# A row scatter at the end of a kernel, cut into two column halves, with the wait for its landing moved from GpSimd to SyncE

## The chip, the core and the metric

The kernel runs on one core of one Trainium2 chip. The metric is device time in microseconds (us) of one execution. The kernel before was executed three times beside this study, with a median of 418.2 us; one more execution was recorded by the profiler. The core's engines are TensorE (PE in the profile, its weight loads PEld), VectorE (DVE), ScalarE (ACT), GpSimd (POOL) and SyncE (SP). Each runs its own queue of instructions; semaphores tie them together.

## The reference

There are 2048 tokens of 512 columns. The first stage adds to each token the result of a gated product with one of four experts, picked by the token's id; the second stage is a feed-forward block whose activations are rounded to 8 bits and whose weights are rounded to -1, 0 and 1, with a Walsh-Hadamard transform ahead of the last product:

```
x = x + tanh(g_xattn[0]) * xattn(layernorm(x), ids, ctx, ctx, ctx)
x = x + tanh(g_ffn[0]) * ffn(layernorm(x), w_gate, w_up, w_down)
ffn(x) = h_bitlinear(silu(bitlinear(x, w_gate)) * bitlinear(x, w_up), w_down)
bitlinear(x, w) = act_quant(x) @ weight_quant(w).T
h_bitlinear(x, w) = act_quant(fwht(x)) @ weight_quant(w).T
```

What matters here is the last line: for each token, the rounded 2048 values times the down weights give 512 columns, which are scaled by a factor per token and added to the token's own 512 columns. The sum is the output.

## The kernel before

**Tiles.** The tokens are sorted by expert at the start (`order`, one number per partition and tile: the row of `x` that stands there), gathered with indirect DMAs into `xs`, and kept as 16 tiles of 128 tokens (NT = 16). At the end of each tile its 128 rows go back to their places in `out` with one indirect DMA, the scatter. The feed-forward stage runs over the 16 tiles as a software pipeline, and after the last of them a function `drain` on each compute engine finishes the four tiles that are still under way. They are called Z, A, B and C there (tiles 12 to 15).

**The last steps of a tile.** TensorE multiplies the rounded and transposed values by the down weights: 16 matmuls of 128 rows by 512 columns that add up in one PSUM bank (`down_product_int`, L597). VectorE scales the bank by `out_s`, adds the tile's rows of `xs` and writes the sum to `res` (`finish`, L1332, semaphore `res_set`). GpSimd waits for `res_set` and issues the scatter (L413 to L416). Two buffers of `res` take turns, so GpSimd then waits until the scatter of the tile before has landed (`stored`, L418) and raises `res_free` (L419), for which `finish` of a later tile waits (L1331).

**The last tile.** Tile C is transposed on TensorE with an identity (L695) and copied out of PSUM by VectorE and ScalarE in turn (L1442, L949), each copy giving four of the 16 blocks. Its down product (L679 to L686) waits for these copies one after the other and adds up in `ps_down_last`, which is bank 0:

```
for m in range(NQ):
    pe.wait_ge((yT_dve_set, yT_act_set)[m % 2], m // 2 + 1)
    for g in range(4):
        block_ = (m + 2) % NQ * 4 + g
        last = nc.tensor.matmul(ps_down_last[:, :], yT_end[:, m, g, :],
                                wq[:, 2, block_ * D:(block_ + 1) * D],
                                start=(m == 0 and g == 0), stop=(m == 3 and g == 3))
last.then_inc(down_done, NQ)
```

`finish(C, c, ps_down_last)` (L1445) and the last scatter follow. The order of all this is written out by hand.

**The end.** GpSimd's last two instructions of its own are waits: for all scatters out of the even buffer (L424) and out of the odd one (L425). Behind them comes what every engine's queue ends with, recorded under L77: a DRAIN, and a semaphore count by which the engines meet. GpSimd collects the counts of the other four engines and then lets all of them go. SyncE's own queue ends with the transposing DMAs of tile B (L302 and L303) and its DRAIN.

**The start.** `order` is made by VectorE (L1026, semaphore `order_set`), and GpSimd's first gather waits for it (L310). VectorE goes on with small instructions on tables (L1032 to L1073) and then waits for the first gather (L1123).

Of the kernel before, what the change touches and what calls it, by code (L numbers as in the profile page):

```python
# [20 lines left out]
I32 = mybir.dt.int32  # L21
# [5 lines left out]
P = 128  # L27
T = 2048
# [26 lines left out]
def ds(i, n=1):  # L55
    return bass.ds(i, n)
# [19 lines left out]
def gated_moe_bitnet_kernel(nc, x, ids, ctxt, wgate, wup, wdown, gates, consts, out):  # L76
    with ExitStack() as persistent:  # L77
        def sb(name, shape, dt, stack=persistent):
            return stack.enter_context(nc.sbuf_tensor(name, shape, dt))
# [10 lines left out]
        xs = sb("xs", [P, NT, D], F32)  # L90
        wq = sb("wq", [P, 3, DC * F], BF16)
        order = sb("order", [P, NT], I32)
        gate_in = sb("gate_in", [P, 2], F32)
        tanh_g = sb("tanh_g", [P, 2], F32)
        wabs = sb("wabs", [P, 4], F32)
# [106 lines left out]
        end_had = (ps_had, ps_up[0])  # L202
        first_h, first_xT = (ps_h, bank[4]), (ps_xT, bank[5])
        first_gate, first_up = (bank[7], bank[4]), (bank[5], bank[6])
        ps_down_last, ps_yT = bank[0], (bank[2], bank[5], bank[3], bank[4])


        in_ids, in_small, in_gate = sem("in_ids"), sem("in_small"), sem("in_gate")
# [31 lines left out]
        yT_done, yT_dve_set, yT_act_set = sem("yT_done"), sem("yT_dve_set"), sem("yT_act_set")  # L240
        yqT_set = [sem(f"yqT_set{m}") for m in range(NQ)]
        stored = [sem("stored0"), sem("stored1")]
        res_free = sem("res_free")

        block = persistent.enter_context(nc.Block())

# [2 lines left out]
        @block.sync  # L249
        def _(sp):  # L250
            sp.dma_start(idt[:, :], ids).then_inc(in_ids, 16)
            sp.dma_start(cst[:, 0:C_RANK], consts[:, 0:C_RANK]).then_inc(in_rank, 16)
            sp.dma_start(cst[:, C_RANK:C_N], consts[:, C_RANK:C_N]).then_inc(in_small, 16)
            sp.dma_start(gate_in[:, :], gates).then_inc(in_gate, 16)
            for e in range(E):
                if e == E - 1:
                    sp.wait_ge(gathered[1], 16)
                sp.dma_start(stage[:, e, :], ctxt[:, e, :]).then_inc(in_slot[e], 16)

            for w in range(3):  # L260
                for c in range(4):
                    if w == 0:
                        sp.wait_ge(ct_lo_set, c + 1)
                        sp.wait_ge(h_done, FIRST)
                    else:
                        sp.wait_ge(wround_set, 4 * (w - 1) + c + 1)
                    sp.dma_start(stage[:, c, :], W_DRAM[w][:, c, :]).then_inc(in_slot[c], 16)

            sp.wait_ge(wround_set, 9)

            def turn_x(t):
                sp.wait_ge(xq_set, t + 1)
                if t >= 1:
                    sp.wait_ge(gate_done, NQ * (t - 1) + 1)
                if t >= 2:
                    sp.wait_ge(up_done, NQ * (t - 1))
                sp.dma_start_transpose(xqT[:, t % 2, :, :], xq[:, t % 2, :]).then_inc(xqT_set, 16)

            def turn_y(t, m):
                if t == NT - 2:  # L280
                    sp.wait_ge((yq_end_set, yq_end_act)[m // 2], m % 2 + 1)
                else:
                    sp.wait_ge(yq_set, t * NQ + (m + 1))
                if t >= 1:
                    sp.wait_ge(down_done, (t - 1) * NQ + (m + 1))
                sp.dma_start_transpose(yqT[:, m, :, :], yq[:, t % 2, 512 * m:512 * (m + 1)]).then_inc(yqT_set[m], 16)

            turn_x(0)
            for t in range(NT + 1):
                if t == 3:  # L290
                    turn_x(4)
                if t >= 4:
                    turn_y(t - 4, 3)
                if t >= 3:
                    turn_y(t - 3, 0)
                    turn_y(t - 3, 1)
                if t != 3 and t + 1 < NT:
                    turn_x(t + 1)
                if t >= 3:
                    turn_y(t - 3, 2)  # L300
            turn_y(NT - 3, 3)
            for m in range(NQ):  # L302
                turn_y(NT - 2, m)  # L303

        @block.gpsimd
        def _(pool):
# [68 lines left out]
            def ffn_factors(t):  # L375
# [3 lines left out]
                if t >= 2:  # L379
# [2 lines left out]
                nc.gpsimd.tensor_scalar(up_s[:, t:t + 1], xamax[:, b:b + 1], up_c[:, :], 1.0, ALU.mult,  # L382
                                        ALU.mult).then_inc(factors_set, 1)

            def half_sum(t):

                b = t % 2
                pool.wait_ge(mixed_set, t + 1)
                pool.dma_start(mixed[:, b, 0, :, :], mixed[:, b, 2, :, :], accum_op=ALU.add).then_inc(sum_done, 16)
# [14 lines left out]
            for t in range(NT + 4):  # L404
                if 3 <= t < NT:
                    y_int_scale(t - 3)
                if 2 <= t and t + 1 < NT:
                    ffn_factors(t + 1)
                    if t >= 4:
                        x_int_scale(t + 1)  # L410
                if t >= 4:
                    r = t - 4
                    pool.wait_ge(res_set, r + 1)  # L413
                    pool.indirect_dma_start(out=out, in_=res[:, r % 2, :], in_offset=None,  # L414
                                            out_offset=bass.IndirectOffsetOnAxis(ap=order[:, r:r + 1], axis=0),
                                            bounds_check=T - 1).then_inc(stored[r % 2], 16)  # L416
                    if r >= 1:
                        pool.wait_ge(stored[(r - 1) % 2], 16 * ((r - 1) // 2 + 1))  # L418
                        pool.nop().then_inc(res_free, 1)  # L419
                if 1 <= t < NT:  # L420
                    half_sum(t - 1)
                if 3 <= t and t + 2 < NT:
                    n = ffn_scale(t + 2, n)
            pool.wait_ge(stored[0], 16 * (NT // 2))  # L424
            pool.wait_ge(stored[1], 16 * (NT // 2))  # L425

        @block.tensor
        def _(pe):
# [205 lines left out]
            def drain():  # L634

                Z, A, B, C = NT - 4, NT - 3, NT - 2, NT - 1

                def mix(n):
                    if n >= 2:
                        pe.wait_ge(mT_set, B * NQ + n - 1)  # L640
                    mix_transposes(B, B % 2, n)

                def had_b(n):
                    pe.wait_ge(y_set, B * NQ + n - 1)
                    hadamard(B, n, end_had[n % 2])

                mix(0)
                mix(1)
                down_product_int(Z, Z % 2, 1)
                had_b(0)  # L650
                down_product_int(Z, Z % 2, 2)
                had_b(1)
                mix(2)
                mix(3)
                down_product_int(Z, Z % 2, 3)
                had_b(2)
                had_b(3)
                pe.wait_ge(res_set, A - 1)
                down_product_int(A, A % 2, 0)
                for n in range(2):  # L660
                    pe.wait_ge(mT_set, B * NQ + n + 3)
                    last_transposes(n)
                for n in range(NQ):
                    pe.wait_ge(y_set, B * NQ + n + 3)
                    hadamard(C, n, end_had[n % 2])
                    if n < 2:
                        last_transposes(n + 2)
                for m in range(1, NQ):
                    down_product_int(A, A % 2, m)
                pe.wait_ge(res_set, B - 1)  # L670
                down_product_int(B, B % 2, 0)
                down_product_int(B, B % 2, 1)
                y_transposes(0)
                y_transposes(1)
                down_product_int(B, B % 2, 2)
                y_transposes(2)
                down_product_int(B, B % 2, 3)
                y_transposes(3)
                for m in range(NQ):  # L679
                    pe.wait_ge((yT_dve_set, yT_act_set)[m % 2], m // 2 + 1)  # L680
                    for g in range(4):
                        block_ = (m + 2) % NQ * 4 + g
                        last = nc.tensor.matmul(ps_down_last[:, :], yT_end[:, m, g, :],  # L683
                                                wq[:, 2, block_ * D:(block_ + 1) * D],
                                                start=(m == 0 and g == 0), stop=(m == 3 and g == 3))
                last.then_inc(down_done, NQ)  # L686

            def y_transposes(m):

# [275 lines left out]
        def _(dve):  # L965
# [63 lines left out]
            row0 = cst[:, C_ROW:C_ROW + NT]  # L1029
            places = cst[:, C_TOK:C_TOK + NT]  # L1030
            part = cst[:, C_PART:C_PART + 1]
            firsts = excl[:, :].rearrange("p (e t) -> p e t", e=E)[:, :, 0]  # L1032
            st.did(nc.vector.tensor_copy(start[:, 0:E], firsts))
            st.did(nc.vector.memset(start[:, E:E + 1], float(T)))
# [290 lines left out]
                dve.wait_ge(yamax_set, t + 1)  # L1325
                nc.vector.reciprocal(yrec[:, b:b + 1], yamax[:, b:b + 1]).then_inc(yrec_set, 1)

            def finish(t, b, bank_=None):

                dve.wait_ge(down_done, t * NQ + NQ)  # L1330
                dve.wait_ge(res_free, t + 1)  # L1331
                stt(res[:, b, :], (ps_down[b] if bank_ is None else bank_)[:, :], out_s[:, ds(t)], rows(t), ALU.mult, ALU.add).then_inc(res_set, 1)  # L1332

            def body(t, b, s, gu=True, bf=True, ym=True, rnd=True, fin=True, ln=True, ln2=True):

# [67 lines left out]
            def drain():  # L1403
# [38 lines left out]
                    nc.vector.tensor_copy(yT_end[:, m, :, :].rearrange("p g t -> p (g t)"),  # L1442
                                          ps_yT[m][:, :]).then_inc(yT_dve_set, 1)
                finish(B, B % 2)
                finish(C, c, ps_down_last)  # L1445

            def flags(t):
                return dict(gu=t < NT, bf=1 <= t <= NT, ym=2 <= t < NT, rnd=3 <= t, fin=4 <= t,
# [89 lines left out]
```

## Time and profile before

| | us |
|---|---|
| three executions | 417.37, 418.2, 419.02 |
| their median | 418.2 |
| the profiled execution, first to last instruction (its span) | 418.4 |
| TensorE busy in it | 389.5 |
| VectorE busy | 365.7 |
| ScalarE busy | 291.3 |
| GpSimd busy | 175.1 |

The profile gives no time of the profiled execution other than its span. A busy time counts compute instructions and the making of indirect DMAs, and not the instructions that a sequencer handles by itself (waits, DRAINs). In a view such an engine name carries a q (POOLq). A row of the timeline has the start in us from the span's start, the length, the engine, the line of the program, the operation, what it writes and reads, and in brackets how long the engine was idle before it and what ended that.

### The profile page before, as it was taken

To read this page: it belongs to the slowest core of one execution; us is meant where nothing else is said; L and a number is where in the kernel's file an instruction comes from. 1 tells how busy PE (TensorE), PEld (TensorE's weight loads), DVE (VectorE), ACT (ScalarE), POOL (GpSimd) and SP (SyncE) were. 2 spreads that over 40 slices of the span, in tenths; PEclk is the share of its full clock that TensorE was granted. 3 is DMA by queue.
4 is the path that set the end of the run, shared out by engine and by line. 5 is a ranking of instruction groups with operands and counts; after the bars stand their busy time and mean duration, and the time that the engine had idled before them with its cause. 6 is when DMAs were issued, how large, how long until landed. Compare 5 with 4: busy or idle time off the path is not lost.

```text
span 418.4 us, 7390 instructions
## 1 busy us (share of the span) xinstructions
PE 389.5 (93%) x2199; PEld 270.4 (65%) x2199; DVE 365.7 (87%) x653; ACT 291.3 (70%) x450; POOL 175.1 (42%) x207
## 2 busy tenths in 40 slices
PE   2798999999999989989999999999999999999881
PEld 1356888888887564756666666666666666667740
DVE  6777587779888889999999999999999999998970
ACT  3546686587875243668788788788788788877950
POOL 0665510114124111053576576576576576522021
PEclk9999999999999999999999999999999999999996
DMA  7749574065000000237266246256246246245241
GB/s 273 238 133 419 177 236 169 1 208 194 2 15 0 13 14 13 52 64 101 54 98 126 56 94 126 56 94 126 57 93 125 59 92 125 64 91 113 55 97 50
DMA packets 48968, 43.66 MB, mean 104 GB/s; under 512 B 42672, under 2 KB 42800, under 8 KB 46896
## 3 DMA queue, kind: packets, MB, share of 16 engines
q1 hardware_dynamic: 44224, 27.11, 24.1%
q0 software_dynamic: 4720, 16.26, 16.9%
q8 instruction: 13, 0.21, 0.2%
q14 instruction: 11, 0.09, 0.1%
HBM read 21.33 MB, written 4.19 MB: 61 GB/s over the span
## 4 chain that ended last, share of the span: by engine, by line
PE 80%; DVE 8%; DMA 4%; issue 3%; ACT 3%; POOL 1%; SPq 0%; DVEq 0%; POOLq 0%; ACTq 0%
PE bank L469 21%; PE bank L590 12%; PE bank L597 11%; PE bank L566 11%; PE bank L573 11%; PE bank L431 9%; PE bank L481 1%; DMA xs<-x_dram,order 1%; DVE prod L1205 1%; DMA yqT<-yq 1%; DVE ct_lo L986 1%; PE bank L534 1%; DMA xqT<-xq 1%; PE bank L683 1%; DVE scratch L1014 1%
## 5 line engine op out<-in xcount | busy, mean ns | idle before, releaser
L590 PEld LDWEIGHTS bank<-cst,mT 128*128 128x128 f32 x512 | 66.5, 191 | 12.9 <-issue 2.1
L590 PE MATMUL bank<-cst,mT 128*128 128x128 f32 x512 | 67.7, 276 | 3.4 <-ACT mT L850 3.4
L597 PE MATMUL bank<-wq,yqT 128*128 128x512 bf16 x240 | 61.3, 379 | 1.4 <-DMA yqT<-yq 1.4
L566 PE MATMUL bank<-wq,xqT 128*128 128x512 bf16 x240 | 61.6, 379 | 0.0
L573 PE MATMUL bank<-wq,xqT 128*128 128x512 bf16 x240 | 61.6, 379 | 0.0
L850 ACT ACTIVATE mT<-bank 128x512 f32<-128x512 f32 x64 | 37.6, 592 | 17.9 <-PE bank L431 17.9
L414 POOL DMA_INDIRECT out_dram<-res,order x16 | 19.5, 1218 | 71.0 <-DVE res L1332 69.2
L838 ACT ACTIVATE y<-y,yqs 128x512 int8<-128x512 f32 x56 | 40.2, 718 | 11.8 <-POOL yqs L372 11.8
L855 ACT ACTIVATE y<-bank 128x512 f32<-128x512 f32 x64 | 37.6, 589 | 9.8 <-PE bank L590 9.6
L875 ACT ACTIVATE sg<-bank,gate_s 128x512 f32<-128x512 f32 x60 | 41.0, 684 | 4.1 <-PE bank L566 3.9
L1205 DVE TENSOR_TENSOR prod<-bank,sg 128x512 f32<-128x512 f32 x64 | 43.4, 677 | 0.6 <-ACT sg L875 0.5
L573 PEld LDWEIGHTS bank<-wq,xqT 128*128 128x128 bf16 x240 | 23.5, 98 | 28.3
L431 PE MATMUL bank<-cst,mixed 128*128 128x128 f32 x256 | 38.0, 273 | 0.5 <-DVE mixed L1224 0.5
L431 PEld LDWEIGHTS bank<-cst,mixed 128*128 128x128 f32 x256 | 31.4, 141 | 10.6 <-issue 0.7
L1311 DVE TENSOR_REDUCE ymax_part<-y 128x1 f32<-128x1024 f32 x30 | 36.3, 1212 | 2.1 <-ACT y L855 1.0
L1232 DVE TENSOR_TENSOR mixed<-prod 128x1024 f32<-128x1024 f32 x32 | 37.8, 1219 | 0.1
L370 POOL TENSOR_SCALAR out_s<-yamax,down_c 128x1 f32<-128x1 f32 x13 | 29.7, 2282 | 19.2 <-DVE yamax L1322 19.2
L1232 DVE TENSOR_TENSOR prod<-bfly 128x1024 f32<-128x1024 f32 x30 | 36.0, 1211 | 0.0
L843 ACT ACTIVATE yq<-y 128x512 bf16<-128x512 int8 x56 | 35.3, 630 | 0.6
L1232 DVE TENSOR_TENSOR bfly<-prod 128x1024 f32<-128x1024 f32 x30 | 35.3, 1217 | 0.0
L597 PEld LDWEIGHTS bank<-wq,yqT 128*128 128x128 bf16 x240 | 23.1, 98 | 17.9 <-DMA yqT<-yq 1.5
L322 POOL TENSOR_SCALAR item_var<-item_mv 128x1 f32<-128x1 f32 x19 | 6.2, 325 | 66.8 <-DVE item_mv L1090 66.6
(158 smaller groups left out, 823.6 us busy)
## 6 DMA issues: line engine op xcount, KB each, us to landing
mixed<-mixed POOLq DMA_DIRECT2D x15, 512.0 KB, 5.6
stage<-ctx_dram SPq DMA_DIRECT2D x4, 1024.0 KB, 8.5
stage<-wgate_dram SPq DMA_DIRECT2D x4, 1024.0 KB, 8.6
stage<-wup_dram SPq DMA_DIRECT2D x4, 1024.0 KB, 4.7
stage<-wdown_dram SPq DMA_DIRECT2D x4, 1024.0 KB, 5.0
yqT<-yq SPq DMA_TRANSPOSE x60, 2.5
cst<-consts_dram SPq DMA_DIRECT2D x1, 274.0 KB, 3.0
xs<-x_dram,order POOLq DMA_INDIRECT x16, 3.8
```

The source lines that it names most:

```text
L431: last = nc.tensor.transpose(bank_[:, c * P:(c + 1) * P], src(c), ident)
L469: last = nc.tensor.matmul(bank_[:, :], l[:, cols], r[:, ds(e * DC + c), :], start=(c == 0 and n == 0), stop=(c == DC - 1 and n == 2))
L566: last = nc.tensor.matmul(ps_gate[:, :], xqT[:, b, c, :], wq[:, 0, c * F + 512 * n:c * F + 512 * (n + 1)], start=(c == 0), stop=(c == DC - 1))
L573: last = nc.tensor.matmul(ps_up[n % 2][:, :], xqT[:, b, c, :], wq[:, 1, c * F + 512 * n:c * F + 512 * (n + 1)], start=(c == 0), stop=(c == ...
L590: last = nc.tensor.matmul(bank_[:, c * P:(c + 1) * P], mT[:, n % 2, c, :], had, start=True, stop=True)
L597: last = nc.tensor.matmul(ps_down[b][:, :], yqT[:, m, g, :], wq[:, 2, block_ * D:(block_ + 1) * D], start=(m == 0 and g == 0), stop=(m == ...
L838: nc.scalar.activation(y8[:, m % 2, :], y[:, b, 512 * m:512 * (m + 1)], ACT.Copy, scale=yqs[:, b:b + 1]).then_inc(yround_set, 1)
L850: nc.scalar.activation(mT[:, n % 2, :, :].rearrange("p c m -> p (c m)"), ps_mT[n % 2][:, :], ACT.Copy).then_inc(mT_set, 1)
L855: nc.scalar.activation(y[:, b, 512 * n:512 * (n + 1)], bank_[:, :], ACT.Copy).then_inc(y_set, 1)
L875: nc.scalar.activation(sg[:, n % 2, :], ps_gate[:, :], ACT.Silu, scale=gate_s[:, b:b + 1]).then_inc(sg_set, 1)
L1205: tt(prod[:, b, 4 * n:4 * n + 4, :].rearrange("p c m -> p (c m)"), up[n % 2][:, :], sg[:, n % 2, :], ALU.mult).then_inc(prod_set, 1)
L1232: return tt(dst[:, :, half], src[:, :, 0], src[:, :, 1], ALU.subtract if half else ALU.add)
```

## The change

The down product of tile C runs twice over the same 16 blocks, each time for 256 of the 512 columns, into bank 0 and then bank 1, and raises `down_done` after each half. VectorE scales and adds each half by itself. GpSimd issues two scatters of 128 rows by 256 columns in place of one; `out` is viewed as 4096 half rows, so VectorE makes two more lists of row numbers, `end_rows` (2 * order and 2 * order + 1), at the start. SyncE takes over the two waits for the landings, behind its last transposes, and GpSimd's queue has nothing left between the last scatter and the DRAIN.

```
+        end_rows = sb("end_rows", [P, 2], I32)
...
-        ps_down_last, ps_yT = bank[0], (bank[2], bank[5], bank[3], bank[4])
+        ps_down_last, ps_yT = (bank[0], bank[1]), (bank[2], bank[5], bank[3], bank[4])
...
             for m in range(NQ):
                 turn_y(NT - 2, m)
+            sp.wait_ge(stored[0], 16 * (NT // 2))
+            sp.wait_ge(stored[1], 16 * (NT // 2 + 1))
...
+            def store_last(half):
+
+                pool.wait_ge(end_rows_set, 1)
+                pool.wait_ge(res_set, NT + half)
+                pool.indirect_dma_start(out=out.rearrange("t (h n) -> (t h) n", h=2),
+                                        in_=res[:, (NT - 1) % 2, D // 2 * half:D // 2 * (half + 1)], in_offset=None,
+                                        out_offset=bass.IndirectOffsetOnAxis(ap=end_rows[:, half:half + 1], axis=0),
+                                        bounds_check=2 * T - 1).then_inc(stored[(NT - 1) % 2], 16)
...
                 if t >= 4:
                     r = t - 4
-                    pool.wait_ge(res_set, r + 1)
-                    pool.indirect_dma_start(out=out, in_=res[:, r % 2, :], in_offset=None,
-                                            out_offset=bass.IndirectOffsetOnAxis(ap=order[:, r:r + 1], axis=0),
-                                            bounds_check=T - 1).then_inc(stored[r % 2], 16)
-                    if r >= 1:
+                    if r == NT - 1:
+                        store_last(0)
+                        store_last(1)
+                    else:
+                        store(r)
+                    if 1 <= r < NT - 1:
                         pool.wait_ge(stored[(r - 1) % 2], 16 * ((r - 1) // 2 + 1))
                         pool.nop().then_inc(res_free, 1)
...
-            pool.wait_ge(stored[0], 16 * (NT // 2))
-            pool.wait_ge(stored[1], 16 * (NT // 2))
...
+                for half in range(2):
+                    for m in range(NQ):
+                        if half == 0:
+                            pe.wait_ge((yT_dve_set, yT_act_set)[m % 2], m // 2 + 1)
+                        for g in range(4):
+                            first = ((m + 2) % NQ * 4 + g) * D + D // 2 * half
+                            last = nc.tensor.matmul(ps_down_last[half][:, 0:D // 2], yT_end[:, m, g, :],
+                                                    wq[:, 2, first:first + D // 2],
+                                                    start=(m == 0 and g == 0), stop=(m == 3 and g == 3))
+                    last.then_inc(down_done, NQ)
...
+            dve.wait_ge(order_set, 1)
+            ts(end_rows[:, 0:1], order[:, NT - 1:NT], 2.0, None, ALU.mult)
+            ts(end_rows[:, 1:2], order[:, NT - 1:NT], 2.0, 1.0, ALU.mult, ALU.add).then_inc(end_rows_set, 1)
...
-                finish(C, c, ps_down_last)
+                dve.wait_ge(res_free, C + 1)
+                for half in range(2):
+                    cols = slice(D // 2 * half, D // 2 * (half + 1))
+                    dve.wait_ge(down_done, (C + 1 + half) * NQ)
+                    stt(res[:, c, cols], ps_down_last[half][:, 0:D // 2], out_s[:, C:C + 1], xs[:, C, cols],
+                        ALU.mult, ALU.add).then_inc(res_set, 1)
```

The function `store` holds the four lines that stood in the loop. The first wait of the new lines on VectorE stands right behind the instruction that makes `order`.

## Rows read from the trace of the kernel before

**Rows 1.** The page: the span, busy times, and the chain that ended last by engine.
```profile
span 418.4 us, 7390 instructions
PE 389.5 (93%) x2199; PEld 270.4 (65%) x2199; DVE 365.7 (87%) x653; ACT 291.3 (70%) x450; POOL 175.1 (42%) x207
PE 80%; DVE 8%; DMA 4%; issue 3%; ACT 3%; POOL 1%; SPq 0%; DVEq 0%; POOLq 0%; ACTq 0%
```

**Rows 2.** The end of the chain that ended last: start us, us, what.
```profile
406.30 3.47 PE bank L683 x16
409.76 0.03 issue
409.79 0.76 DVE res L1332
410.55 0.02 issue
410.58 0.03 POOLq L414
...
411.34 0.98 POOL out_dram L414
```

**Rows 3.** Line L77: duration ns min/median/max, first and last start us.
```profile
L77 POOLq EVENT_SEMAPHORE  x2: 17/17/17, 418.2 to 418.3; - x2
L77 SPq DRAIN  x1: 379/379/379, 402.7 to 402.7; - x1
L77 POOLq DRAIN  x1: 3907/3907/3907, 414.3 to 414.3; - x1
```

**Rows 4.** Line L425, GpSimd's last own wait, columns as in rows 3.
```profile
L425 POOLq EVENT_SEMAPHORE  x1: 17/17/17, 414.0 to 414.0; - x1
```

**Rows 5.** Line L414 from 411 us to the end: the last scatter's landing.
```profile
DMA to landing us min/median/max: 2.7/2.7/2.7
```

**Rows 6.** Two windows: busy time of PE, PEld, DVE, ACT, POOL; clock, DMA share, GB/s.
```profile
412.00:414.10 2.10, 0.00 (x0) 0.00 (x0) 0.00 (x0) 0.00 (x0) 0.32 (x1) 0.50 0.31 125
414.10:418.40 4.30, 0.00 (x0) 0.00 (x0) 0.00 (x0) 0.00 (x0) 0.00 (x0) 0.50 0.00 0
```

**Rows 7.** The timeline of the end: last transposes, last product, ScalarE's last copy, GpSimd.
```profile
405.91 0.39 PE L695 MATMUL bank<-ident_bf,yq 128*128 128x128 bf16 x4
406.13 3.62 PE L683 MATMUL bank<-wq,yT_end 128*128 128x512 bf16 x16
406.33 0.60 ACT L949 ACTIVATE yT_end<-bank 128x512 bf16<-128x512 f32 x1 [1.58 <-PE bank L695]
407.66 0.98 POOL L414 DMA_INDIRECT out_dram<-res,order  x1 [1.78 <-DMA out_dram<-res,order]
```

**Rows 8.** L683 and L695 by themselves: duration ns min/median/max.
```profile
L683 PEld LDWEIGHTS bank<-wq,yT_end x16: 98/98/98, 406.1 to 409.2; 128*128 128x128 bf16 x16
L683 PE MATMUL bank<-wq,yT_end x16: 379/379/379, 406.1 to 409.4; 128*128 128x512 bf16 x16
L695 PE MATMUL bank<-ident_bf,yq x16: 219/219/219, 403.5 to 406.1; 128*128 128x128 bf16 x16
```

**Rows 9.** VectorE's timeline at the start, around the new instructions' place.
```profile
9.50 0.17 DVE L1026 SCALAR_TENSOR_TENSOR order<-order_part 128x16 int32<-128x16 f32 x1
10.35 0.24 DVE L1042 SCALAR_TENSOR_TENSOR tile_e<-cst,start,tile_e 128x16 f32<-128x16 f32 x1
15.92 0.69 DVE L1087 BATCH_NORM_STATS2 item_stats<-xs 128x6 f32<-128x512 f32 x1 [2.05 <-DMA xs<-x_dram,order]
```

**Rows 10.** GpSimd's indirect DMAs: two gathers in a row, and all 16 scatters.
```profile
46.27 1.02 POOL L314 DMA_INDIRECT xs<-x_dram,order  x1 [0.30 <-issue]
47.59 1.02 POOL L314 DMA_INDIRECT xs<-x_dram,order  x1 [0.30 <-issue]
L414 POOL DMA_INDIRECT out_dram<-res,order x16: 977/1285/1304, 207.0 to 411.3; - x16
```

**Rows 11.** Line L1531, the program's opening: GpSimd's only other DRAIN.
```profile
L1531 POOLq DRAIN  x1: 174/174/174, 0.3 to 0.3; - x1
```

More of the change, by code:

```diff
@@ L242, in gated_moe_bitnet_kernel @@
         stored = [sem("stored0"), sem("stored1")]
-        res_free = sem("res_free")
+        res_free, end_rows_set = sem("res_free"), sem("end_rows_set")
         block = persistent.enter_context(nc.Block())
@@ L383, in ffn_factors, with store @@
                                         ALU.mult).then_inc(factors_set, 1)
+            def store(r):
+                pool.wait_ge(res_set, r + 1)
+                pool.indirect_dma_start(out=out, in_=res[:, r % 2, :], in_offset=None,
+                                        out_offset=bass.IndirectOffsetOnAxis(ap=order[:, r:r + 1], axis=0),
+                                        bounds_check=T - 1).then_inc(stored[r % 2], 16)
+            def store_last(half):
[5 more added lines that the diff above has]
+                                        bounds_check=2 * T - 1).then_inc(stored[(NT - 1) % 2], 16)
             def half_sum(t):
@@ L678, in drain @@
                 y_transposes(3)
[L679 to L686, printed above, removed]
+                for half in range(2):
[8 more added lines that the diff above has]
+                    last.then_inc(down_done, NQ)
             def y_transposes(m):
@@ L1326, in y_reciprocal, with finish @@
                 nc.vector.reciprocal(yrec[:, b:b + 1], yamax[:, b:b + 1]).then_inc(yrec_set, 1)
-            def finish(t, b, bank_=None):
+            def finish(t, b):
                 dve.wait_ge(down_done, t * NQ + NQ)
                 dve.wait_ge(res_free, t + 1)
-                stt(res[:, b, :], (ps_down[b] if bank_ is None else bank_)[:, :], out_s[:, ds(t)], rows(t), ALU.mult, ALU.add).then_inc(res_set, 1)
+                stt(res[:, b, :], ps_down[b][:, :], out_s[:, ds(t)], rows(t), ALU.mult, ALU.add).then_inc(res_set, 1)
             def body(t, b, s, gu=True, bf=True, ym=True, rnd=True, fin=True, ln=True, ln2=True):
```

## The prediction

> **What bounds the kernel now.** I read the page first. The span is 418.4 us, TensorE is busy for 93% of it, and the chain that ended last is TensorE's for 80% [rows 1]. The change touches none of the matmuls that make up this share except the last 16, so what it is worth is read at the end of the chain [rows 2], where TensorE is through. The last product ends at 409.76, the scaling and adding takes VectorE 0.76 us to 410.55, GpSimd starts to make the scatter at 411.34 and is done at 411.34 + 0.98 = 412.32. There the chain stops, as this view follows work alone; the span goes on for 418.4 - 412.3 = 6.1 us. The lines behind it are found by asking for the last wait and for the line under which the queues end. GpSimd's wait for the landing is over at 414.0 [rows 4], which is 411.34 plus the 2.7 us that the last scatter takes from issue to landing [rows 5]. Then GpSimd's DRAIN runs from 414.3 for 3.907 us to 418.2, and the engines are let go by 418.4 [rows 3]. In the 4.3 us from 414.1 on no engine is busy and the DMA share is 0.00 [rows 6]: everything has landed, and the DRAIN alone is on the path. So the end consists of four pieces in a row: add and scatter, the flight, the DRAIN, the release.
>
> **The second product in halves.** Sixteen matmuls of 512 columns take 3.62 us, each being recorded with 0.379, so they start (3.62 - 0.379) / 15 = 0.216 us apart; four of 128 columns take 0.39 with 0.219 each, so 0.057 apart [rows 7, 8]. A line between the two gives 0.110 for 256 columns, and 0.272 for one. The 32 small matmuls start at 406.13 as before. The first half's last one starts 15 x 0.110 later and ends at 408.05; its last four need ScalarE's copy, which is over at 406.33 + 0.60 = 406.93 [rows 7], half a microsecond before their turn at 407.45. The second half's last one starts 31 x 0.110 after 406.13 and ends at 409.81, 0.06 later than now. The 16 additional weight loads of 0.098 [rows 8] are counted at nothing: they lie beside the running matmuls, since even the 128-column ones follow each other every 0.057, faster than one load's recorded length.
>
> A page of the Trainium skill speaks against this. "TensorE: Matmul & The Clock Gate", section "Back-to-back issue gap", gives 81 ns for a pair of load and matmul at 128 columns and 131 ns at 512 in a sustained stream, so splitting a product would cost: a straight line between them, an estimate from that page, is 98 ns at 256, and 32 x 98 - 16 x 131 ns is 1.04 us more. This trace differs from both figures, with 57 and 216 ns, and the measurement decides.
>
> **Scaling and adding in halves.** The nearest rows of the same operation are 0.76 us for 512 columns [rows 2] and 0.24 for 16 [rows 9]; between them 256 columns take 0.49. It cannot be under half of 0.76, 0.38, nor should it be over 0.76. With the 0.03 us between product and start [rows 2], the first half is in `res` at 408.57 and the second at 410.33, 0.22 earlier than now. The wait for `res_free` stands ahead of both. It is raised when the scatter made from 404.9 on has landed, by 407.66, when the next one's row gives that landing as what ended its wait [rows 7], so it is 0.4 us early.
>
> **Two scatters.** From `res_set` to the start of the making, 411.34 - 410.55 = 0.79 us pass [rows 2]. The first is then made from 409.36 on, when GpSimd has been free since 407.66 + 0.98 = 408.64 [rows 7], and the second from 411.12. These are 1.76 apart, and gatherings in a row start 1.32 apart [rows 10], so neither holds up the other. Making one takes 0.98 here and up to 1.30 elsewhere [rows 10]; as there are still 128 rows to each I take 0.98, with half of that as the lower bound. The second is made by 412.10, instead of 412.32. The first of the two, its flight included, is hidden by the second product. In flight I leave the second at 2.7, to 413.8; half as many bytes can only make it shorter.
>
> **The wait.** On SyncE nothing stands behind the two waits but its DRAIN and the meeting of the engines. SyncE has been idle since its DRAIN at 402.7 [rows 3], so all it can be late with is its count: 413.8 plus at most the 0.379 of that DRAIN is 414.2. GpSimd, which stood at its waits from 412.3 to 414.0, goes straight to its DRAIN. Nothing is late in its place as long as the DRAIN ends after 414.2. **The disputed term** is where the DRAIN's 3.9 us come to lie. The trace has no DRAIN behind a scatter in flight, so they are bounded: at best the DRAIN costs the 0.174 of the one in the program's opening [rows 11], at worst its 3.907 are paid twice. In rows 6 it runs while nothing is in flight, no packet moves and no engine works. So it was not waiting for data, and the row nearest to it is itself: I take 3.907 from the moment at which the making ends.
>
> **The start.** The two instructions for `end_rows` and the wait ahead of them take some 0.5 us (two of 0.24 at most, as the small ones around them [rows 9]). Behind them VectorE now idles 2.05 us for the first gather [rows 9], which depends on `order` alone; this covers them. Without that cover they would cost 0.5.
>
> **The sum.** 412.10 + 3.91 + the 0.2 of the release is 416.2, against a span of 418.4: 2.2 us less, of which 0.2 are the halves' and 2.0 (414.3 - 412.3) are the wait's. The span stands 0.2 above the median of the three executions, 418.2, so I forecast 416.0. The three spread over 1.6 us, and about 0.5%, or 2.1 us, is what a measurement of this kernel can tell from no change: the forecast sits on that border.
>
> **The rivals.**
> - *The wait moves nothing.* The DRAIN does by itself what the wait did: its 3.9 us start only when the transfers have landed. For it: 3.9 us against the opening's 0.174 must have to do with what GpSimd did in between, and that is indirect DMAs above all. Against it: in rows 6 the landing was over before. Then 413.8 + 3.9 + 0.2 is 417.9, and against the median 417.7.
> - *The DRAIN was long only as it came late.* It costs next to nothing, and SyncE's count at 414.2 sets the end: 414.4, or 414.2 against the median. For it there is the opening's 0.174 [rows 11]; against it, that nothing else was going on in those 3.9 us. "VectorE: DVE Perf Modes" of the Trainium skill, section "The DRAIN you can't avoid", has about 12 ns for the DRAINs at a program's ends on all engines; by that figure this rival would hold; the 3.907 of rows 3 disagrees.
> - *Slower: the DRAIN is paid twice.* If it is a pass over GpSimd's transfers that has to be done again when one of them is found unfinished, it starts at 412.1, ends the first pass at 416.0 and the second at 419.9, and the release is at 420.1: 1.7 us slower, 419.9 against the median. It decides from the point at which the DRAIN begins ahead of the landing, which it does here by 1.7 us. Nothing in the trace shows a pass that is repeated.
> - *The weight loads lie bare.* 16 x 0.098 = 1.6 us more in the second half, which passes straight to the end: 417.6. The transposes' 0.057 speaks against it.
>
> **How the numbers follow.** Forecast 0.50; the wait moves nothing 0.25; a short DRAIN 0.12; paid twice 0.07; loads bare 0.06. The forecast's own range is 0.8 us to either side by the spread of the executions, and 0.6 more to either side for the halves: below if making and adding each take half of the whole (0.49 and 0.11 less), above if they take 1.30 and 0.76 (0.32 and 0.27 more). That is 414.6 to 417.4. To hold 8 in 10 the range must take in the second and the fifth case, 417.7 with 0.8 of spread: 414.6 to 418.5. The short DRAIN and the repeated one are left out, 0.19 together. Over 0.5% faster is under 416.1: some 0.28 of the forecast's 0.50 and the whole 0.12 of the short DRAIN, 0.40. Over 0.5% slower is above 420.3, which only the repeated DRAIN with the spread reaches: 0.03. The rest, 0.57, is no change that can be told.
>
> **What the profile after would show.** GpSimd's DRAIN with 3.9 us that ends some 3.9 after the second scatter's making: forecast right. A DRAIN that ends 3.9 after the landing, at about 417.7 or later: the first rival. Two scatter rows 1.8 us apart, the halves of the product 1.76 apart, and SyncE's DRAIN near 414 show the smaller steps. The forecast is wrong if the DRAIN's length changes, or if VectorE no longer waits for the first gather at the start, so that the two new instructions are on the path.

## The result, and the profile after

The kernel after took 415.57 us (median of seven executions, 414.85 to 417.29), the kernel before 418.15 in seven executions of the same comparison. The ratio is 0.9939 with a 95% interval of 0.9922 to 0.9956: 2.6 us or 0.61% less, somewhat more than the half per cent that such a measurement can tell from no change.

The page of the execution that was profiled:

```profile
span 415.3 us, 7428 instructions
PE 388.8 (94%) x2215; PEld 271.8 (65%) x2215; DVE 366.2 (88%) x656; ACT 291.3 (70%) x450; POOL 176.1 (42%) x208
PE 76%; DVE 10%; issue 4%; DMA 3%; ACT 3%; POOL 1%; POOLq 0%; DVEq 0%; SPq 0%; ACTq 0%
```

Against [rows 1] there are 16 more matmuls and weight loads, three more instructions on VectorE and one more scatter on GpSimd, as the change has it. The spans of the two profiled executions are 3.1 us apart, and not all of that is the change's: GpSimd's eighth gather already starts at 35.28 here and at 36.10 before, in code that differs by the few small instructions at the start alone, and the last product starts at 405.01 here and at 406.13 in [rows 7]. Over ten profiled executions of kernels whose code up to there differs by a few small instructions at the most, that start lay anywhere between 402.9 and 406.1. So all that follows is measured over one stretch, from the first matmul of the last product to the end of the span: 12.27 us before, 10.24 us after, 2.03 less.

The end in the timeline of the kernel after (start us, length, engine, line, what; in brackets the idle time before and what ended it):

```profile
405.01 3.66 PE L703 MATMUL bank<-wq,yT_end 128*128 128x256 bf16 x32
406.55 0.98 POOL L391 DMA_INDIRECT out_dram<-res,order  x1 [1.19 <-DVE res L1355]
407.18 0.48 DVE L1472 SCALAR_TENSOR_TENSOR res<-bank,out_s,xs 128x256 f32<-128x256 f32 x1 [1.44 <-POOLq L439]
408.53 0.97 POOL L399 DMA_INDIRECT out_dram<-res,end_rows  x1 [1.01 <-DVE res L1472]
408.71 0.48 DVE L1472 SCALAR_TENSOR_TENSOR res<-bank,out_s,xs 128x256 f32<-128x256 f32 x1 [1.05 <-PE bank L703]
410.06 0.97 POOL L399 DMA_INDIRECT out_dram<-res,end_rows  x1 [0.55 <-issue]
```

The second scatter is made by 411.03, 6.01 us behind the first matmul of the product; before it was 6.19 [rows 2, 7]. The queues' ends under L77, and SyncE's last wait (duration ns min/median/max, first and last start us):

```profile
L306 SPq EVENT_SEMAPHORE  x1: 17/17/17, 412.5 to 412.5; - x1
...
L77 POOLq EVENT_SEMAPHORE  x2: 17/17/17, 415.1 to 415.1; - x2
L77 POOLq DRAIN  x1: 5192/5192/5192, 409.8 to 409.8; - x1
...
L77 SPq DRAIN  x1: 13/13/13, 412.7 to 412.7; - x1
```

GpSimd's DRAIN has a longer record than in [rows 3], 5.192 us, because it begins while the second scatter is still being made: from 409.83 to 415.03. From the end of the making, 411.03, it runs for 4.00 us, and the second half lands inside that, at 412.47. Two windows of the kernel after, from the end of the making on (busy time of PE, PEld, DVE, ACT, POOL; clock, DMA share, GB/s):

```profile
411.10:412.60 1.50, 0.00 (x0) 0.00 (x0) 0.00 (x0) 0.00 (x0) 0.00 (x0) 1.00 0.24 87
412.60:415.30 2.70, 0.00 (x0) 0.00 (x0) 0.00 (x0) 0.00 (x0) 0.00 (x0) 0.76 0.00 0
```

What is to be seen: in [rows 6] the time without any DMA was 4.3 us, now it is 2.7. The DRAIN still is what ends last. It only has part of its length beside the flight now, where before it stood behind it.

### The profile page after: what moved, and what is told of

Read it like the earlier page. It is cut to its first block, busy times and chain, and to the rows that moved or that the text cites. A ratio compares the mean times of both kernels' runs of the same rounds, so it can differ in the third digit from the quotient of the medians.

```text
span 415.3 us, 7428 instructions
## 1 busy us (share of the span) xinstructions
PE 388.8 (94%) x2215; PEld 271.8 (65%) x2215; DVE 366.2 (88%) x656; ACT 291.3 (70%) x450; POOL 176.1 (42%) x208
## 3 DMA queue, kind: packets, MB, share of 16 engines
q0 software_dynamic: 4736, 16.26, 17.4%
## 4 chain that ended last, share of the span: by engine, by line
PE 76%; DVE 10%; issue 4%; DMA 3%; ACT 3%; POOL 1%; POOLq 0%; DVEq 0%; SPq 0%; ACTq 0%
PE bank L487 21%; PE bank L608 12%; PE bank L615 11%; PE bank L591 10%; PE bank L584 10%; PE bank L449 9%; DMA yqT<-yq 2%; DVE prod L1228 2%; PE bank L499 1%; DMA xs<-x_dram,order 1%; DVE ct_lo L1006 1%; PE bank L552 1%; ACT y L858 1%; DVE bfly L1255 1%; DVE mixed L1255 1%
## 5 line engine op out<-in xcount | busy, mean ns | idle before, releaser
L391 POOL DMA_INDIRECT out_dram<-res,order x15 | 18.5, 1233 | 68.0 <-DVE res L1355 68.0
```

## The experiments

The table gives, for each profiled execution: the median time and its ratio to the kernel before where one was measured (against the executions of that kernel in the same comparison, whose median was 418.4 for e1 to e5); then within the end, in us, from the first matmul of the last product to the end of the last making (a), from there to its landing (b), from the landing to the end of GpSimd's DRAIN (c), and the whole stretch to the end of the span, which takes in 0.2 more for the release.

| kernel | us | ratio (95%) | a | b | c | stretch |
|---|---|---|---|---|---|---|
| before | 418.15 | | 6.19 | 1.70 | 4.16 | 12.27 |
| after | 415.57 | 0.9939 (0.9922 to 0.9956) | 6.01 | 1.44 | 2.56 | 10.24 |
| e1, the wait alone | 416.30 | 0.9960 (0.9944 to 0.9976) | 6.19 | 1.70 | 2.21 | 10.33 |
| e2, the halves alone | 417.31 | 0.9985 (0.9968 to 1.0002) | 6.02 | 1.44 | 4.24 | 11.92 |
| e3, after, early DRAIN | 413.57 | 0.9883 (0.9853 to 0.9912) | 6.02 | 1.44 | 0.25 | 7.93 |
| e4, before, early DRAIN | 415.31 | 0.9922 (0.9908 to 0.9936) | 6.18 | 1.71 | 0.64 | 8.76 |
| e5, e1, early DRAIN | 414.67 | 0.9913 (0.9899 to 0.9928) | 6.18 | 1.71 | 0.21 | 8.36 |
| e6, DRAIN after the gathers | 415.1 (one) | | 6.01 | 1.45 | 1.36 | 9.06 |
| e7, e3, DRAIN once the sums landed | 413.15 (one) | | 6.02 | 1.45 | 0.25 | 7.94 |
| e8, sums in two transfers | 420.96 (one) | | 6.02 | 1.44 | 3.78 | 11.46 |
| e9, e3, no waits for landings | 413.52 (one) | | 6.02 | 1.45 | 0.25 | 7.94 |

**e1: the wait alone.** The kernel before, with its two last waits moved to SyncE and the last tile left whole.

```
             for m in range(NQ):
                 turn_y(NT - 2, m)
+            sp.wait_ge(stored[0], 16 * (NT // 2))
+            sp.wait_ge(stored[1], 16 * (NT // 2))
...
-            pool.wait_ge(stored[0], 16 * (NT // 2))
-            pool.wait_ge(stored[1], 16 * (NT // 2))
```

> The kernel before with the two landing waits on SyncE alone; the last tile stays whole. If the DRAIN's length is its own and it starts once the last scatter is made: it ends about 3.9 us after that, the stretch from the first matmul of the last product to the end shrinks from 12.3 us by 2.0 to about 10.3, and the time by about 2.0 us (ratio 0.995). If the DRAIN waits for landings and its work comes after them: the stretch stays at 12.0 to 12.3.

Its last making in the timeline, and the end under L77:

```profile
409.17 0.98 POOL L416 DMA_INDIRECT out_dram<-res,order  x1 [2.70 <-DVE res L1332]
```

```profile
L77 POOLq DRAIN  x1: 5022/5022/5022, 409.0 to 409.0; - x1
L77 SPq DRAIN  x1: 13/13/13, 412.1 to 412.1; - x1
```

The making ends at 410.15 and the DRAIN at 414.07, 3.92 behind it: the length of [rows 3], 3.907, now counted from the making. The stretch is 1.94 shorter, so the wait accounts for nearly all that the change gave there.

**e2: the halves alone.** The kernel after, with the waits back on GpSimd.

```
-            sp.wait_ge(stored[0], 16 * (NT // 2))
-            sp.wait_ge(stored[1], 16 * (NT // 2 + 1))
...
+            pool.wait_ge(stored[0], 16 * (NT // 2))
+            pool.wait_ge(stored[1], 16 * (NT // 2 + 1))
```

> The changed kernel with the landing waits back on GpSimd. If the halves are worth what the rows say, the second scatter is made 0.2 us earlier than the whole one was, counted from the first matmul of the last product, and the end moves by 0.2 to 0.5 us (the flight of half the bytes is shorter too); DRAIN 3.9 to 4.0 us behind the landing. The ratio cannot be told from 1. If the halves carry the gain instead, the stretch is near 10.2.

```profile
L77 POOLq DRAIN  x1: 3988/3988/3988, 410.6 to 410.6; - x1
```

The stretch is 0.35 shorter: 0.17 up to the making, 0.26 in the flight of half as many bytes, and 0.08 of that is lost again, because the DRAIN, which stands behind the landing here as it did before, takes 3.988 in place of 3.907. In time the ratio's interval takes in 1. The 0.08 was the first hint: this kernel differs in GpSimd's queue by one transfer more, 48 instead of 47 (16 gathers, 15 accumulating transfers, with which `half_sum` adds one half of a tile to the other by DMA, and 16 or 17 scatters).

**e3: an early DRAIN.** The kernel after, with one more DRAIN in GpSimd's loop, ahead of tile 12's scatter, when 43 of the transfers have been issued and five are left.

```
             for t in range(NT + 4):
+                if t == NT:
+                    nc.gpsimd.drain()
```

> The changed kernel with one more DRAIN on GpSimd ahead of the scatter of tile 12, where GpSimd idles for 17 us. Theory one, the DRAIN's length goes by the number of GpSimd's transfers since the last DRAIN (3.907 us for 47 is 0.083 each, 4.0 for 48 the same): the early one takes about 3.6 us unseen (43 transfers), the one at the end some 0.4 us (5), and SyncE's count of the landing becomes the end, about 2.3 us earlier: ratio to the kernel before near 0.988. Theory two, the length is fixed: both take 3.9 us and the time is that of the changed kernel, ratio 0.994.

The early DRAIN, SyncE's last wait and the end, in the rows of their lines:

```profile
L425 POOLq DRAIN  x1: 7787/7787/7787, 378.0 to 378.0; - x1
...
L306 SPq EVENT_SEMAPHORE  x1: 17/17/17, 411.8 to 411.8; - x1
...
L77 POOLq DRAIN  x1: 2887/2887/2887, 409.2 to 409.2; - x1
L77 SPq DRAIN  x1: 13/13/13, 412.1 to 412.1; - x1
```

The DRAIN at the end is over at 412.07, only 1.69 behind the making, which ended at 410.38. So the 4 us are not a property of the end of a program: they go with what GpSimd has behind it since its last DRAIN. The 0.25 between the landing, 411.82, and the DRAIN's end is about what it takes SyncE to pass its wait and its DRAIN, so this run leaves open whether GpSimd's DRAIN waits for the landing by itself.

**e4 and e5: the early DRAIN elsewhere.** The same edit in the kernel before (e4), and in e1 (e5).

> The kernel before with nothing but the early DRAIN ahead of the scatter of tile 12. Only 4 transfers are left for the DRAIN at the end, and GpSimd has waited for the landing itself. If the length goes by the number of transfers, with what the two runs of 48 and 32 give (0.45 + 0.074 each), it is 0.7 us, against 3.9, and the stretch from the last product's first matmul to the end is 9.1 in place of 12.3; ratio about 0.992. If the 1.7 us behind the last scatter with 5 left were the DRAIN's own work and no wait for the landing, it is 1.6 us here, and the stretch 10.0.

> Early DRAIN and the landing waits on SyncE, but the last tile in one piece. The landing sets the end now, so the halves are worth their whole chain: the second half scatter was made 0.2 us earlier than a whole one and flew 1.44 us against 1.70. The stretch from the last product's first matmul to the end is 7.9 with the halves and should be 8.4 here; ratio to the kernel before about 0.990, 0.001 worse than with the halves, within the interval.

Of e4, the last making and the two DRAINs:

```profile
409.95 0.97 POOL L416 DMA_INDIRECT out_dram<-res,order  x1 [2.70 <-DVE res L1334]
```

```profile
L77 POOLq DRAIN  x1: 380/380/380, 412.9 to 412.9; - x1
...
L406 POOLq DRAIN  x1: 7706/7706/7706, 378.0 to 378.0; - x1
```

In e4 GpSimd still waits for the landing, and the DRAIN behind it takes 0.380 us with four transfers to its account, where 47 took 3.907. That is 0.082 for each transfer: (3.907 - 0.380) / 43. The 0.380 is less than the 0.7 expected, which rested on e6; why e6 is out of line is told below. The kernel before with this one instruction more has a stretch of 8.76, shorter than the kernel after has with its whole change. e5 comes to 8.36 and e3 to 7.93: with most of the DRAIN's work out of the way the flight sets the end, and the halves are worth 0.43. In time e3 to e5 can't be told apart, as their intervals overlap.

**e6: the DRAIN after the gathers.** The kernel after, with the added DRAIN behind the 16 gathers, in the first stage.

```
             for k in range(5, NI):
...
+                if k == 8:
+                    nc.gpsimd.drain()
```

> The changed kernel with the additional DRAIN early on, when the 16 gathers are through. By the number of transfers: 16 x 0.083 = 1.3 us for the early one, 32 x 0.083 = 2.7 us behind the last scatter for the one at the end, and the end 1.3 us earlier than in the changed kernel. By bytes moved (a quarter of GpSimd's 16.3 MB are gathers) 1.0 and 3.0 us. Fixed length: 3.9 and 3.9.

```profile
409.24 0.97 POOL L399 DMA_INDIRECT out_dram<-res,end_rows  x1 [0.70 <-issue]
```

```profile
L413 POOLq DRAIN  x1: 1997/1997/1997, 65.2 to 65.2; - x1
...
L77 POOLq DRAIN  x1: 4009/4009/4009, 409.0 to 409.0; - x1
```

The early one first waits for the instruction before it, which ends at 65.83, and is over 1.41 later; 16 transfers at 0.082 are 1.31. The one at the end is over 2.82 behind its making; 32 at 0.082 are 2.62. Both are over, by 0.10 and 0.19. That is more than the 0.05 of constant work that e7, below, gives, and the table under "Together" takes it up.

**e7: the early DRAIN once the sums have landed.** e3, with a wait for the last accumulating transfer ahead of the early DRAIN.

```
                 if t == NT:
+                    pool.wait_ge(sum_done, 16 * (NT - 1))
                     nc.gpsimd.drain()
```

> As the kernel with the early DRAIN and the halves, with a wait for the last accumulating transfer ahead of the early DRAIN. That DRAIN then begins with everything landed and 43 transfers behind it. If its 6.2 us behind the last making were mostly a wait for landings, it takes 3.6 us now (0.45 + 43 x 0.074); if VectorE's work beside it slows it, some 6 us. The end of the kernel does not move.

```profile
L426 POOLq DRAIN  x1: 3580/3580/3580, 382.9 to 382.9; - x1
...
L77 POOLq DRAIN  x1: 2895/2895/2895, 408.2 to 408.2; - x1
```

43 transfers, all landed: 3.580 us. With e4's four in 0.380 this gives (3.580 - 0.380) / 39 = 0.082 for each and 0.05 besides, and the 47 and 48 of before and e2, which are not used in it, should then take 3.90 and 3.99.

**e8: more transfers, the same bytes.** The kernel after, with each of the 15 accumulating transfers of GpSimd issued in two halves.

```
-                pool.dma_start(mixed[:, b, 0, :, :], mixed[:, b, 2, :, :], accum_op=ALU.add).then_inc(sum_done, 16)
+                for g in (0, 4):
+                    pool.dma_start(mixed[:, b, 0, g:g + 4, :], mixed[:, b, 2, g:g + 4, :],
+                                   accum_op=ALU.add).then_inc(sum_done, 16)
...
-                    pe.wait_ge(sum_done, t * 16 + 16)
+                    pe.wait_ge(sum_done, t * 32 + 32)
```

> The changed kernel with each of GpSimd's 15 accumulating transfers split into two of half the size: 63 transfers in place of 48, and the same bytes. By number the DRAIN ends 15 x 0.08 = 1.2 us later behind the last making, 5.1 to 5.2 us in place of 4.0; by bytes it stays at 4.0.

```profile
412.72 0.97 POOL L399 DMA_INDIRECT out_dram<-res,end_rows  x1 [0.55 <-issue]
```

```profile
L77 POOLq DRAIN  x1: 6420/6420/6420, 412.5 to 412.5; - x1
```

The DRAIN is over at 418.91, 5.22 behind the making, against 4.00 after: 1.22 for 15 transfers, 0.082 each, with not a byte more. Nor do the packets set the price: the pages have 6896 of them in GpSimd's queue (q0) here, 4736 in after and e2, and 4720 before. So 15 transfers more came with 2160 packets here, one more came with 16 there, and each cost about 0.08. All of GpSimd's transfers here cover 128 partitions, so a price per transfer can't be told from one per partition of each. Only the end says something here; the time as a whole also has the divided sums in it, which move the last product's start to 407.7.

**e9: no instruction waits for the landings.** e3 without SyncE's two waits.

```
-            sp.wait_ge(stored[0], 16 * (NT // 2))
-            sp.wait_ge(stored[1], 16 * (NT // 2 + 1))
```

> As the kernel with the early DRAIN and the halves, with SyncE's two landing waits taken out, so that no instruction waits for the last landings. If GpSimd's DRAIN itself waits until its transfers have landed, it still ends 0.25 us behind the landing, and the stretch from the last product's first matmul to the end stays at 7.9. If the 1.7 us behind the last making were work of its own that only happened to end there, the same end but with no fixed distance to the landing; if SyncE's count set the end, the DRAIN ends at 0.05 + 5 x 0.082 = 0.46 us behind the making, and the stretch falls to some 6.7.

Of e9, the last making, the flight in the last rows of its line, and the end:

```profile
408.80 0.97 POOL L397 DMA_INDIRECT out_dram<-res,end_rows  x1 [0.57 <-issue]
```

```profile
DMA to landing us min/median/max: 2.4/2.4/2.4
```

```profile
L77 POOLq DRAIN  x1: 2892/2892/2892, 408.6 to 408.6; - x1
...
L77 SPq DRAIN  x1: 379/379/379, 400.6 to 400.6; - x1
```

SyncE is through by 401.0 and nothing waits for the scatters, yet the DRAIN ends where e3's did, 0.25 behind the landing. So GpSimd's DRAIN itself doesn't end while one of its transfers is in flight. This answers what e3 left open.

**Together.** All DRAINs at which GpSimd's transfers were landed, or whose work outlasted the flight, against 0.05 + 0.082 for each transfer since the last DRAIN (the two constants are from e4 and e7):

| | transfers | last one | measured us | by count |
|---|---|---|---|---|
| e4, end | 4 | landed | 0.380 | 0.38 |
| e6, early, from the end of the instruction before it | 16 | landed | 1.405 | 1.36 |
| e7, early | 43 | landed | 3.580 | 3.58 |
| before | 47 | landed | 3.907 | 3.90 |
| e2 | 48 | landed | 3.988 | 3.99 |
| e1, from the making | 47 | in flight | 3.915 | 3.90 |
| after, from the making | 48 | in flight | 3.997 | 3.99 |
| e8, from the making | 63 | in flight | 5.222 | 5.22 |

In the other DRAINs the flight of the last transfer was long beside the count, and the count alone falls short. What they have in common is the time behind the landing, and it is half the count, 0.05 + 0.041 for each transfer:

| | transfers | making to landing, us | landing to the DRAIN's end, us | half the count |
|---|---|---|---|---|
| e5, end | 4 | 1.71 | 0.205 | 0.21 |
| e3, e7, e9, end | 5 | 1.44 to 1.45 | 0.246 to 0.247 | 0.26 |
| e6, end | 32 | 1.45 | 1.361 | 1.36 |
| e3, e4, e5, e9, early | 43 | 4.27 to 4.46 | 1.810 to 1.811 | 1.81 |

So the DRAIN behaves like two passes of 0.041 for each transfer. The first begins with the end of the making; the second begins when the first is through and the last transfer has landed, whichever is later. The end of the kernel is thus the later of two, the making plus 0.041 for each transfer and the landing, and behind that another 0.041 for each and 0.05. With two constants from landed DRAINs this gives sixteen of the seventeen DRAINs behind GpSimd's transfers within about 0.01 us, and e6's early one within 0.04. It was worked out from the traces afterwards: no run was made to test it, and what a pass does is not shown.

## Why the prediction came out as it did

The forecast was 416.0 us, and the measured time is 415.57.

**The disputed term: right in size, only half described.** The prediction set the DRAIN's 3.907 from the end of the making, against the wait that stood between the two. e1 has 3.915 there, and the wait's gain is 1.94 for the predicted 2.0. But 3.907 was used as a fixed length, "the row nearest to it is itself". It is a sum over the kernel's 47 transfers, and it grows with the change's own additional scatter: 4.00 from the making in the kernel after. The prediction had named a change of the DRAIN's length as a sign that it was wrong; the 0.09 are that sign, and a small one. That the whole 3.9 us could be counted from the making is in part luck. By the two passes, only the first can lie beside the flight. It outlasted the flight here, 1.93 us (47 x 0.041) against 1.70 in e1 and 1.97 against 1.44 in after, so the landing cost nothing; with the 32 transfers of e6 it does not, 1.31 against 1.45. The prediction had no such condition.

**The halves: 0.2 predicted, about 0.1 in the changed kernel.** That is the mis-sized term. Up to the making the steps held: matmuls of 0.273 (0.272 predicted), the product's halves 1.75 apart (1.76), adding 0.48 (0.49), making 0.97 (0.98).

```profile
L703 PE MATMUL bank<-wq,yT_end x32: 272/273/273, 405.0 to 408.4; 128*128 128x256 bf16 x32
```

From the end of the add to the making it is 0.86 instead of 0.80 (0.79 predicted), with one more wait, for `end_rows`, in that queue. So the second scatter is made 0.17 earlier and not 0.22, and the DRAIN then takes 0.08 more for the 48th transfer, which the prediction did not count. The difference of the stretches of e1 and after is 0.09. The 0.3 us that the flight became shorter by, 2.7 to 2.4 from issue to landing, lie under the DRAIN. They count where the landing sets the end (e2, and e3 against e5).

**`res_free` was not early.** The prediction had it raised 0.4 us ahead of the first half. In the timeline above the first half's add starts at 407.18 and what ended VectorE's wait is GpSimd's L439, that is `res_free`; the product's half was done at 406.93. The scatters were made 1.53 apart and not 1.76; in e2 and e3, where `res_free` was not late, it is 1.67. It cost nothing, because the second half does not wait for it.

**SyncE.** Its DRAIN stands at 412.7 with 0.013 us, 2.3 ahead of the end: nothing was late in the place of the wait, as predicted.

**The start.** VectorE's timeline of the kernel after, to be read beside [rows 9]:

```profile
9.27 0.18 DVE L1046 SCALAR_TENSOR_TENSOR order<-order_part 128x16 int32<-128x16 f32 x1
9.48 0.15 DVE L1053 TENSOR_SCALAR end_rows<-order 128x1 int32<-128x1 int32 x1
9.55 0.14 DVE L1054 TENSOR_SCALAR end_rows<-order 128x1 int32<-128x1 int32 x1
...
15.18 0.69 DVE L1110 BATCH_NORM_STATS2 item_stats<-xs 128x6 f32<-128x512 f32 x1 [1.27 <-DMA xs<-x_dram,order]
```

The tables behind `order` take 0.26 us more, not 0.5, and VectorE still waits 1.27 for the first gather. The cover held.

**From span to time: a wrong account that cancelled.** "The span stands 0.2 above the median" set a span beside times as if they were the same. Each execution's time is its span and about 2 us more: 1.96 on average over 22 executions of the kernel before, so its profiled one, at 418.4, took about 420.4, some 2 above the median. As only a difference was carried over, 2.2 us, the forecast was not hurt. The profiled execution of the kernel after took 417.07, 1.5 above its median. Both profiled executions thus lie above their medians by unlike amounts, which is how the spans can be 3.1 apart and the medians 2.6.

**What the rest is.** The stretch gives 2.03. The time outside the span is 1.81 after (seven executions, 1.77 to 1.85) against 1.96, so 0.15 more. What remains of 2.6 is 0.4, well inside the interval of the ratio, 1.8 to 3.3 us; it was not followed. So the time came out a little better than forecast while the stretch gave less than the 2.2 of the sum: it is the stretch, and not the nearness of 415.57 to 416.0, that bears the sum out.

**The rivals.** *The wait moves nothing* had its premise right, as e9 shows: the DRAIN waits for the landings by itself. Its price was wrong, for not all of the work per transfer begins at the landing. In e1 the first half ran beside the flight, and its stretch of 10.33 rules the 417.7 out. *The DRAIN was long only as it came late* is wrong for the kernel before, but the 0.380 that the DRAIN took in e4, and the 0.25 from landing to end in e9, show what it describes: a GpSimd DRAIN with little to its account. "VectorE: DVE Perf Modes" of the Trainium skill, section "The DRAIN you can't avoid", has about 12 ns for such a DRAIN; SyncE's 13 ns in after agree, its 379 ns and GpSimd's 3.907 us in [rows 3] do not. *Paid twice*: the DRAIN began ahead of the landing in after and e1 and took its 3.9 to 4.0 once; the two passes are halves of that. *The weight loads lie bare*: the product took 3.66 us for 3.62, so the loads are covered. The estimate from "TensorE: Matmul & The Clock Gate" of the Trainium skill, section "Back-to-back issue gap", was 1.04 more; the trace has 0.04.

## What to carry to other kernels

Where a kernel ends in a wait for its last stores on the same engine whose DRAIN follows, look at how long that DRAIN is: moving the wait to an idle engine lets the flight and the first part of the DRAIN run side by side. On GpSimd the DRAIN's length here went by the number of transfers issued since the last one, so one more DRAIN in a gap in which GpSimd is idle anyway took more off the end (the kernel before by 3.5 us of stretch, the changed one by another 2.3) than the whole change did. e3, at 413.57 us and a ratio of 0.9883, is the best of those timed several times; its interval lies below that of after, and its stretch is the shortest, with those of e7 and e9. And price an instruction that looks like a constant by asking what it could be a sum over.

## What the hardware showed that was not expected

- GpSimd's DRAIN took 0.05 us and 0.082 for each transfer that GpSimd had issued since its last DRAIN, by number and not by bytes or packets (e8). It does not end while a transfer is in flight, even where no instruction waits for the landing (e9).
- About half of that work, 0.041 for each transfer, stands behind the last landing. The early DRAIN of e3 shows it most plainly: it was issued with the last accumulating transfer in flight, which landed at 383.97, and ended at 385.78. That is 1.81 later, half the count of 43, and not 0.25 as with five. In e7, with the landing waited for ahead of it, the whole 3.58 follow. What stays open is what the DRAIN does for each transfer, and the 0.04 by which e6's early one is over. The early DRAINs cost no time, as GpSimd had nothing to do until the next scatter.
- SyncE's DRAIN took 379 ns right behind its transposing DMAs (before, e2, e4, e9) and 13 ns behind its waits (after, e1, e3, e5).
- The kernels with the halves have 1.8 us outside the span (1.81 in after and e2, 1.83 in e3), those with the whole tile 1.96 to 1.99 (before, e1, e4, e5), in every execution. What makes the difference was not looked for.
